# Blending a gate from a difference that GpSimd makes, with new loop orders on four engines

## The diff under test

With t = tanh(z/2), the blend is written as 4*x + (t-1)*(x-n). GpSimd makes x-n in the place of the candidate n (`difference`), one half at a time, on a new semaphore. VectorE multiplies it with t-1 (`blend_cand`) and adds 4*x (`blend`); `blend_x` and its semaphore are gone. The orders of the main loop on TensorE, ScalarE, VectorE and GpSimd are also changed. The declarations of the semaphores are left out here.

```diff
@@ -625,28 +625,28 @@
                 conv_a2(p)
                 kernel_chunk(p, 2)
                 conv_ma(p)
+                if more:
+                    conv1(p + 1, 0)
+                kernel_chunk(p, 3)
                 conv_mc(p)
                 if more:
-                    conv1(p + 1, 0)
+                    conv1(p + 1, 1)
+                turn_y(p - 1, 1)
                 conv_mb(p)
-                kernel_chunk(p, 3)
                 kernel_chunk(p, 4)
                 conv_c1(p)
-                turn_y(p - 1, 1)
-                conv_b1(p)
                 kernel_chunk(p, 5)
                 kernel_chunk(p, 6)
                 conv_c2(p)
-                if more:
-                    conv1(p + 1, 1)
                 neighbours(p, 0)
+                conv_b1(p)
                 kernel_chunk(p, 7)
+                if more:
+                    messages(p + 1, 0)
                 conv_b2(p)
                 if more:
-                    messages(p + 1, 0)
+                    messages(p + 1, 1)
                 neighbours(p, 1)
-                if more:
-                    messages(p + 1, 1)
                 gates(p, 0)
                 if more:
                     turn_rows(p + 1)
@@ -854,53 +854,51 @@
             for p in range(1, NP):
                 more = p + 1 < NP
                 kernel_exp(p, 0)
+                if more:
+                    take_x(p + 1, 0)
+                    take_x(p + 1, 1)
+                gate_z(p - 1, 1)
+                hi_att(p, 0)
                 kernel_exp(p, 1)
-                hi_att(p, 0)
-                gate_z(p - 1, 1)
-                kernel_exp(p, 2)
-                if more:
-                    take_x(p + 1, 0)
-                main_conv(p)
                 candidate(p - 1, 1)
                 hi_att(p, 1)
-                if more:
-                    take_x(p + 1, 1)
+                kernel_exp(p, 2)
+                if more:
+                    take_h1(p + 1, 0)
+                main_conv(p)
+                kernel_exp(p, 3)
                 hi_att(p, 2)
-                kernel_exp(p, 3)
+                if more:
+                    hi_phases(p + 1, 0)
+                    take_h1(p + 1, 1)
+                hi_att(p, 3)
                 kernel_exp(p, 4)
-                if more:
-                    take_h1(p + 1, 0)
-                hi_att(p, 3)
                 normalise(p - 1, 0)
+                kernel_exp(p, 5)
                 hi_att(p, 4)
-                kernel_exp(p, 5)
                 kernel_exp(p, 6)
-                if more:
-                    take_h1(p + 1, 1)
+                normalise(p - 1, 1)
                 hi_att(p, 5)
-                normalise(p - 1, 1)
                 hi_att(p, 6)
+                hi_conv(p, 0)
                 hi_nmp(p, 0)
                 kernel_exp(p, 7)
-                hi_conv(p, 0)
                 hi_att(p, 7)
                 if more:
+                    hi_phases(p + 1, 1)
                     hi_msg(p + 1, 0)
+                    hi_msg(p + 1, 1)
                 hi_nmp(p, 1)
+                hi_conv(p, 1)
+                if more:
+                    hi_phases(p + 1, 2)
                 take_gh(p, 0)
-                hi_conv(p, 1)
-                if more:
-                    hi_msg(p + 1, 1)
-                    hi_phases(p + 1, 1)
                 gate_r(p, 0)
                 gate_z(p, 0)
-                if more:
-                    hi_phases(p + 1, 2)
                 candidate(p, 0)
-                if more:
-                    hi_phases(p + 1, 0)
+                take_gh(p, 1)
+                if more:
                     lhs(p + 1)
-                take_gh(p, 1)
                 gate_r(p, 1)
             gate_z(NP - 1, 1)
             candidate(NP - 1, 1)
@@ -1044,22 +1042,17 @@
                                                op1=ALU.add).then_inc(cand_in_made, 1)
 
 
-            def blend_x(p, h):
+            def blend_cand(p, h):
+                dve.wait_ge(cand_diff_made, half(p, h))
                 dve.wait_ge(tanh_z_made, half(p, h))
-                xs = by_phase(nodes(p, h))
-                nc.vector.scalar_tensor_tensor(out=xs, in0=two(PS_Z[h]), scalar=3.0, in1=xs, op0=ALU.add, op1=ALU.mult
-                                               ).then_inc(x_part_made, 1)
-
-            def blend_cand(p, h):
-                dve.wait_ge(cand_made, half(p, h))
                 nc.vector.scalar_tensor_tensor(out=PS_Z[h], in0=PS_Z[h], scalar=1.0, in1=cand, op0=ALU.subtract,
                                                op1=ALU.mult).then_inc(cand_part_made, 1)
 
             def blend(p, h):
-                dve.wait_ge(x_part_made, half(p, h))
                 dve.wait_ge(cand_part_made, half(p, h))
                 xs = by_phase(nodes(p, h))
-                nc.vector.tensor_tensor(xs, xs, two(PS_Z[h]), ALU.subtract).then_inc(y_made, 1)
+                nc.vector.scalar_tensor_tensor(out=xs, in0=xs, scalar=4.0, in1=two(PS_Z[h]), op0=ALU.mult, op1=ALU.add
+                                               ).then_inc(y_made, 1)
 
             def statistics(p, h):
                 dve.wait_ge(y_turned, half(p, h))
@@ -1175,7 +1168,6 @@
             candidate_in(0, 0)
             rhs(1)
             lo_msg(1, 0)
-            blend_x(0, 0)
             lo_phases(1, 2)
             blend_cand(0, 0)
             lo_phases(1, 0)
@@ -1184,60 +1176,56 @@
 
             for p in range(1, NP):
                 more = p + 1 < NP
+                reset(p - 1, 1)
                 mask_kernel(p, 0)
-                reset(p - 1, 1)
+                candidate_in(p - 1, 1)
+                statistics(p - 1, 0)
                 mask_kernel(p, 1)
-                statistics(p - 1, 0)
-                blend_x(p - 1, 1)
-                candidate_in(p - 1, 1)
+                aggregate(p - 1, 0)
+                lo_att(p, 1)
+                blend_cand(p - 1, 1)
+                blend(p - 1, 1)
                 mask_kernel(p, 2)
-                aggregate(p - 1, 0)
+                mask_kernel(p, 3)
                 take_a(p)
-                blend_cand(p - 1, 1)
-                lo_att(p, 1)
-                blend(p - 1, 1)
+                statistics(p - 1, 1)
+                lo_att(p, 3)
+                mask_kernel(p, 4)
+                aggregate(p - 1, 1)
+                if more:
+                    lo_phases(p + 1, 0)
+                mask_kernel(p, 5)
                 take_c(p)
-                mask_kernel(p, 3)
-                mask_kernel(p, 4)
-                lo_att(p, 3)
-                statistics(p - 1, 1)
-                aggregate(p - 1, 1)
-                mask_kernel(p, 5)
+                mask_kernel(p, 6)
                 sum_conv(p, 0)
-                mask_kernel(p, 6)
                 lo_att(p, 5)
+                lo_conv(p, 0)
+                lo_nmp(p, 0)
+                if more:
+                    take_msg(p + 1, 0)
+                mask_kernel(p, 7)
+                lo_att(p, 7)
+                if more:
+                    take_msg(p + 1, 1)
+                    hi_coord(p + 1)
                 take_b(p)
-                lo_nmp(p, 0)
-                mask_kernel(p, 7)
-                if more:
-                    take_msg(p + 1, 0)
-                lo_att(p, 7)
-                lo_conv(p, 0)
-                if more:
-                    take_msg(p + 1, 1)
+                lo_nmp(p, 1)
                 sum_conv(p, 1)
-                lo_nmp(p, 1)
-                if more:
-                    hi_coord(p + 1)
+                if more:
+                    lo_phases(p + 1, 1)
+                lo_conv(p, 1)
+                if more:
                     lo_msg(p + 1, 0)
-                lo_conv(p, 1)
-                if more:
-                    lo_msg(p + 1, 1)
+                    lo_phases(p + 1, 2)
                 reset(p, 0)
                 candidate_in(p, 0)
-                blend_x(p, 0)
-                if more:
+                if more:
+                    lo_msg(p + 1, 1)
                     rhs(p + 1)
-                    lo_phases(p + 1, 0)
                 blend_cand(p, 0)
-                if more:
-                    lo_phases(p + 1, 2)
                 blend(p, 0)
-                if more:
-                    lo_phases(p + 1, 1)
             reset(NP - 1, 1)
             candidate_in(NP - 1, 1)
-            blend_x(NP - 1, 1)
             blend_cand(NP - 1, 1)
             blend(NP - 1, 1)
             for h in range(2):
@@ -1260,6 +1248,10 @@
                 pool.wait_ge(att_hi_made, chunk(p, c))
                 tt(att_lo[:, k, :], att[:, c // 2 % 2, :], att_hi[:, k, :].bitcast(F32), ALU.subtract
                    ).then_inc(even_att_lo_made, 1)
+
+            def difference(p, h):
+                pool.wait_ge(cand_made, half(p, h))
+                tt(two(cand), by_phase(nodes(p, h)), two(cand), ALU.subtract).then_inc(cand_diff_made, 1)
 
             def add_x(p, h):
                 pool.wait_ge(a_part_made, pair(p))
@@ -1374,26 +1366,30 @@
```

(97 more changed lines are left out.)

## The computation

```python
h = relu(bn1(conv1d(xc, conv1_w)));  h = bn2(conv1d(h, conv2_w, pad=8))      # 17 taps
x_conv = relu(h + xc)
s = x @ w_se.T + b_se                                                        # 3 coordinates
A = exp(-dist(s, s)) * mask
x_nmp = A @ relu(x @ w_msg.T + b_msg)
gi = concat([x_conv, x_nmp]) @ w_ih.T + b_ih;  gh = x @ w_hh.T + b_hh
r = sigmoid(gi_r + gh_r);  z = sigmoid(gi_z + gh_z)
nn_ = tanh(gi_n + r * gh_n)
out = layernorm(x + (1.0 - z) * nn_ + z * x)
```

## The kernel as it stood

| | |
|---|---|
| time, median of 3 runs | 346.28 us (346.11 to 346.29) |
| profiled execution, its own time | 346.89 us |
| its span in the trace | 345.1 us |
| mean granted clock of TensorE | 0.977 |
| TensorE matmul busy | 320.8 us (93%) |
| VectorE busy | 250.7 us (73%) |
| ScalarE busy | 218.4 us (63%) |
| GpSimd busy | 179.4 us (52%) |
| share of TensorE in the chain that ended last | 89% |

### One profiled run, no edit

The page is one execution under the profiler, slowest core; times in us unless marked ns, Lnnn a source line. Parts: engine busy times, 40 slices in busy tenths (PEclk is TensorE's granted clock), DMA queues, the critical chain, the costliest instruction groups (busy, mean ns, idle before and its releaser), DMA issues.

```text
span 345.1 us, 5570 instructions
## 1 busy us (share of the span) xinstructions
PE 320.8 (93%) x1928; PEld 283.8 (82%) x1928; DVE 250.7 (73%) x481; ACT 218.4 (63%) x395; POOL 179.4 (52%) x249
## 2 busy tenths in 40 slices
PE   1669999999999999999999999999999999999961
PEld 1558888998889988899889988899889988898850
DVE  2778987976688657976688757976787757986562
ACT  3368665678476767578467666578566676667333
POOL 4045785187705893187804893177803894146003
PEclk9969999999999999999999999999999999999995
DMA  6700180015300540006300550016300430001001
GB/s 203 315 0 2 54 310 11 0 33 213 123 0 3 209 157 2 0 12 233 122 3 1 190 177 3 0 15 231 122 0 2 151 128 27 2 1 64 0 0 61
DMA packets 11931, 27.42 MB, mean 79 GB/s; under 512 B 896, under 2 KB 9472, under 8 KB 9856
## 3 DMA queue, kind: packets, MB, share of 16 engines
q1 hardware_dynamic: 11904, 27.08, 22.5%
HBM read 22.88 MB, written 4.19 MB: 78 GB/s over the span
## 4 chain that ended last, share of the span: by engine, by line
PE 89%; DVE 5%; ACT 2%; POOL 1%; DMA 1%; issue 1%; SPq 0%; ACTq 0%; POOLq 0%; DVEq 0%
PE ps_ac L404 6%; PE ps_ac L405 6%; PE ps_ac L406 6%; PE ps_b L404 5%; PE ps_b L406 5%; PE ps_b L405 5%; PE ps_acc L404 5%; PE ps_acc L405 5%; PE ps_acc L406 5%; PE ps_ma L404 4%; PE ps_ma L406 4%; PE ps_ma L405 4%; PE ps_dist L459 4%; PE ps_misc L435 4%; PE ps_misc L404 4%; PE ps_misc L406 3%
## 5 line engine op out<-in xcount | busy, mean ns | idle before, releaser
L1261 POOL TENSOR_TENSOR att_lo<-att,att_hi 128x512 fp32r<-128x512 f32 x32 | 42.1, 1317 | 76.5 <-ACT att_hi L725 76.5
L717 ACT ACTIVATE ps_dist<-ps_dist 128x512 f32<-128x512 f32 x64 | 35.6, 586 | 33.8 <-PE ps_dist L459 33.8
L404 PE MATMUL ps_ac<-ph_hi,w_hi 128*128 128x256 f32 x136 | 39.9, 293 | 0.3 <-DVE a_part L990 0.3
L405 PE MATMUL ps_ac<-ph_lo,w_hi 128*128 128x256 f32 x136 | 39.1, 288 | 0.0
L406 PE MATMUL ps_ac<-ph_hi,w_lo 128*128 128x256 f32 x136 | 39.0, 287 | 0.0
L968 DVE TENSOR_TENSOR ps_dist<-ps_dist,mask 128x512 f32<-128x512 f32 x32 | 22.2, 693 | 11.4 <-ACT ps_dist L717 11.4
L404 PE MATMUL ps_b<-ph_hi,w_hi 128*128 128x256 f32 x104 | 30.0, 288 | 0.0
L406 PE MATMUL ps_b<-ph_hi,w_lo 128*128 128x256 f32 x104 | 29.5, 283 | 0.0
L405 PE MATMUL ps_b<-ph_lo,w_hi 128*128 128x256 f32 x104 | 29.4, 283 | 0.0
L404 PEld LDWEIGHTS ps_ac<-ph_hi,w_hi 128*128 128x128 f32 x136 | 26.5, 195 | 1.5 <-issue 0.5
L405 PEld LDWEIGHTS ps_ac<-ph_lo,w_hi 128*128 128x128 f32 x136 | 26.4, 194 | 0.8
(11 more groups left out here) (236 smaller groups left out, 1034.9 us busy)
## 6 DMA issues: line engine op xcount, KB each, us to landing
mask<-in_maskT SPq DMA_DIRECT2D x16, 1024.0 KB, 5.0
out_dram<-staged SPq DMA_DIRECT2D x16, 256.0 KB, 2.2
x<-in_xT SPq DMA_DIRECT2D x5, 512.0 KB, 4.5
staged<-in_xT SPq DMA_DIRECT2D x2, 512.0 KB, 5.5
staged<-in_conv SPq DMA_DIRECT2D x1, 576.0 KB, 6.2
staged<-in_gate SPq DMA_DIRECT2D x1, 576.0 KB, 3.8
x<-in_xT SPq DMA_DIRECT2D x2, 256.0 KB, 3.4
staged<-in_conv SPq DMA_DIRECT2D x1, 512.0 KB, 5.2
```

The lines of the kernel that those rows point to most:

```text
L404: nc.tensor.matmul(dst, lhs_hi, rhs_hi, start=start, stop=False)
L405: nc.tensor.matmul(dst, lhs_hi, rhs_lo, start=False, stop=False)
L717: nc.scalar.activation(ps_dist[:, c % 2, :], ps_dist[:, c % 2, :], ACT.Exp, scale=-1.0).then_inc(kern_made, 1)
L1261: tt(att_lo[:, k, :], att[:, c // 2 % 2, :], att_hi[:, k, :].bitcast(F32), ALU.subtract).then_inc(even_att_lo_made, 1)
```

## Expected

TensorE was taken to set the pace between first batches and last gates, leaving only the end exposed: 346.28 + 1.4 (subtraction and hop) + 0.1 (new orders) = 347.8 us, range 347.2 to 349.2; chance of slower 0.85.

## Measured

The kernel needs nearly the same time, 0.45% more.

The changed kernel is slower. In runs taken beside each other it took 347.37 us (median of 12) against 346.03 us for the kernel before: a ratio of 1.0045, 95% interval 1.0031 to 1.0058, which is 1.6 us (1.1 to 2.0 us) of 346.03 us.

A forecast was written before the change was run, and what follows sets the result against it.

The forecast's parts named there:

- The size, 1.4 us: At the end, after the last candidate: GpSimd's new subtraction, about 1.32 us, and a semaphore hop add 1.4 us together.
- work taken off VectorE buys nothing in the pairs: Between first batches and last gates: dropping a VectorE instruction of about 0.7 us per half gains nothing, TensorE never waits.
- The allowance for the new orders, 0.1 us more in all: Changed loop orders: they can add time if ScalarE and VectorE aren't free at once; 0.1 us allowed in all.
- The doubt: Distance chunk 6 in the loop: comes about 1.9 us after chunk 4, which needs 1.73 us from matmul to mask.
- The strongest rival: First batches: new orders close small waits, at most about 1.4 us, cancelling the end: 346.3 us; chance of same 0.10.

## Afterwards

### Why the prediction was right

The forecast was about 1.5 us slower, nearly all of it at the end. The medians differ by 1.34 us, the ratio gives 1.6 us (1.1 to 2.0 us).

**The main cause: after the last matmul the blend is a chain, and GpSimd's subtraction now stands in it.** Before, VectorE multiplied x by the gate (334.19 to 334.87) while ScalarE made the candidate beside it (from 334.32), and VectorE went on 0.72 us after the candidate began. Now the subtraction (1.29 us) needs the candidate, and the product needs the subtraction, so VectorE goes on after 2.09 us, and TensorE's wait ahead of the last transposes goes from 2.8 to 4.1 us. With the last half alone blended in the old way, the kernel took 346.54 us against 346.65 us of the kernel before, run beside it (ratio 0.9994, 0.9980 to 1.0009); with that one subtraction made twice it took 349.42 us (1.0074). The end, from the last pair's gate on, took 19.34 us before, 20.67 us after and 21.89 us with the second subtraction: 1.33 us for the first subtraction and 1.22 us for the second.

From the sum on, the chain that ended last doesn't go over the last transposes, although TensorE's wait ahead of them shows the same delay. It goes over VectorE's statistics of the first half, which stand behind the blend in VectorE's order: they begin at 336.62 us, although TensorE had turned that half by 332.70 us. They take 0.89 us, and ahead of the blend VectorE sits idle for 2.12 us until the subtraction is done. So part of the loss may hang on that order too; a kernel with these statistics ahead of the blend was not run.

**The size, 1.4 us, came from GpSimd's strided subtraction of the same shape, 1.32 us, and a hop.** It measured 1.33 us: VectorE goes on 1.37 us later (1.29 us of subtraction and a 0.08 us hop from ScalarE, 333.88 to 333.96), and the sum follows the product 0.08 us sooner (0.73 against 0.81 us from start to start). That makes 1.29 us, and the last normalisation also begins 1.29 us later, counted from the last pair's gate; the other 0.04 us are less than the rounding of the spans. VectorE's sum of the same size takes 0.69 us, so GpSimd is about 1.9 times slower at it. The Trainium skill says this of two-input elementwise work too ("GPSIMD Engine Reference", section "3.1 Elementwise — side-by-side cycle accounting": 1.96 times at 2,048 elements); the trace agrees at 512.

**The step "work taken off VectorE buys nothing in the pairs" held.** TensorE was busy for all 39.10 us of a pair's window before and after. With the third VectorE instruction put back into every half and GpSimd's subtraction taken out, in the new orders, the five middle pairs took 195.12 us against 195.10 us.

**The allowance for the new orders, 0.1 us more in all, was small enough but had the wrong sign.** With the new orders and the old blend, the stretches behind the first gate took 0.29 us less than before. The doubt was chunk 6 of the distance kernel, which now comes only four taps and a chunk after chunk 4, whose place it takes. In the trace after, chunk 4 and its mask:

```profile
152.16 0.40 PE L459 MATMUL ps_dist<-dist_rhs,dist_lhs 128*128 128x512 f32 x1
...
152.59 0.58 ACT L717 ACTIVATE ps_dist<-ps_dist 128x512 f32<-128x512 f32 x1 [0.61 <-PE ps_dist L459]
...
153.26 0.69 DVE L966 TENSOR_TENSOR att<-ps_dist,mask 128x512 f32<-128x512 f32 x1 [0.56 <-ACT ps_dist L717]
...
153.84 0.68 PE L459 MATMUL ps_dist<-dist_rhs,dist_lhs 128*128 128x512 f32 x2
...
154.36 0.28 PE L404 MATMUL ps_ac<-ph_hi,w_hi 128*128 128x256 f32 x1
```

The mask ends at 153.95, 1.79 us after the matmul began; the row at 153.84 is chunks 5 and 6, and at the step of 0.23 us between such matmuls chunk 6 is due at about 154.07. It is a tight fit, about 0.1 us: the next matmul begins 0.52 us after chunk 5, against two steps of 0.23 us, so the two chunks cost TensorE about 0.06 us there. All the same a middle pair is 0.07 us shorter than before (195.10 against 195.44 us for five); what in the new orders gives that back was not taken apart.

**What it left out.** The first pair is 0.24 us longer. There the candidate's chain through GpSimd reaches TensorE once more. The stretch to the second pair's gate took 39.29 us with the new blend in the new orders and 38.98 us with the old blend in them, so it is the blend. The timeline after, with the subtraction, the two VectorE instructions of the blend, one of another task between them, and the transposes that wait for the blend:

```profile
58.47 0.69 ACT L772 ACTIVATE staged<-ps_dist,vec 128x512 f32<-128x512 f32 x1
...
59.24 1.53 POOL L1254 TENSOR_TENSOR staged<-x,staged 128x512 f32<-128x512 f32 x1 [3.24 <-ACT staged L772]
...
60.80 0.70 DVE L1048 SCALAR_TENSOR_TENSOR ps_ac<-ps_ac,staged 128x512 f32<-128x512 f32 x1 [1.22 <-POOL staged L1254]
...
61.41 0.97 DVE L979 TENSOR_TENSOR ph_lo<-phases,ph_hi 128x792 fp32r<-128x792 f32 x1
...
62.30 0.68 DVE L1054 SCALAR_TENSOR_TENSOR x<-x,ps_ac 128x512 f32<-128x512 f32 x1
...
63.04 0.66 PE L576 MATMUL ps_acc<-ident,x 128*128 128x128 f32 x4
```

The blend ends at 62.98 and the transposes begin at 63.04. The two chunks ahead of them began at 62.33 and take 0.23 us each, so TensorE was ready at about 62.79 and lost about 0.25 us. The five middle pairs gave 0.34 us back and the last one took 0.09 us more. That these small terms cancel, so that the sum came out at the size of the end alone, is luck. The strongest rival, that the new orders close the small waits of the first batches and so cancel the end, could not have come true: those waits lie at 31.8 to 36.9 us, in the first pair, whose orders the change leaves as they were. They were 0.6, 0.3 and 0.3 us, where the forecast had estimated at most 1.4 us in all, and are 0.7, 0.2 and 0.2 us.

**Two parts of the change must be told apart.** With the old orders and the new blend the kernel took 350.3 us (1.0110, 1.0088 to 1.0132): VectorE waited 10.7 us in all for GpSimd's differences (8.6 us of it in the pairs), the low part of a chunk stood behind that wait, and TensorE behind the low part. With the new orders and the old blend it took 346.43 us (0.9990, 0.9976 to 1.0005). The orders repair what the blend does in the pairs; at the end TensorE has no matmul left that could cover the chain.

### What to carry to other kernels

When one engine is busy without a gap, a saving on another engine is worth nothing there, and a new link in a dependence chain costs only where that chain is bare: look at the fill and the drain of the pipeline first, and sum those. An instruction that already runs beside another on the chain is free; to replace it with one that must stand in the chain, on a slower engine, is a loss even though the instruction count falls. For the last round of a loop, a form with a shorter chain can be kept apart from the form of the body: with the old blend in the last half alone, the loss was gone.

### What the runs showed of the hardware

GpSimd and VectorE hold each other up in some of these rows. VectorE's copy of the coordinates (`hi_coord`, 128x48, SBUF to SBUF) has a mean of 246 ns in the kernel before and 746 ns after, 4.0 us over its eight. In the new orders six of the eight fall beside GpSimd's subtractions in `phases`; with the old blend in the new orders the mean is 749 ns, so this comes from the orders. The timeline before, then after:

```profile
130.68 0.18 DVE L932 CAST rows<-msg_sum 128x48 fp32r<-128x48 f32 x1
```

```profile
125.49 1.33 POOL L341 TENSOR_TENSOR phases<-phases 128x528 f32<-128x528 f32 x1
...
126.03 0.84 DVE L930 CAST rows<-msg_sum 128x48 fp32r<-128x48 f32 x1
```

It ends at 126.87, 0.05 us after GpSimd's instruction; the other five end 0.04 or 0.05 us after theirs. A longer VectorE instruction shows it too, in the run with the new blend in the old orders:

```profile
176.26 1.32 POOL L1257 TENSOR_TENSOR staged<-x,staged 128x512 f32<-128x512 f32 x1 [3.45 <-ACT staged L772]
...
176.97 1.45 DVE L981 TENSOR_TENSOR ph_lo<-phases,ph_hi 128x792 fp32r<-128x792 f32 x1 [0.53 <-ACT ph_hi L691]
...
179.06 0.97 DVE L981 TENSOR_TENSOR ph_lo<-phases,ph_hi 128x792 fp32r<-128x792 f32 x1
```

This subtraction of two SBUF tensors takes 0.97 us alone and 1.45 us when it begins 0.61 us before GpSimd's ends. Where VectorE's begins first, GpSimd's is the longer one: in the first pair of the changed kernel its subtraction took 1.53 us beside such an instruction, against a median of 1.31 us. A small one shows it in a middle pair of the changed kernel:

```profile
154.16 0.95 DVE L979 TENSOR_TENSOR ph_lo<-phases,ph_hi 128x792 fp32r<-128x792 f32 x1
154.32 0.85 POOL L1317 TENSOR_TENSOR var<-mean_var,eps 128x4 f32<-128x4 f32 x1 [0.32 <-DVE mean_var L1068]
```

GpSimd's `var` takes 0.20 us where no such instruction runs beside it. Here it takes 0.85 us and ends 0.06 us after VectorE's. So in these rows the instruction that begins second is the one that is held: it takes longer by somewhat less than the overlap (0.48 us for 0.61 us, 0.22 us for 0.34 us), and a small one ends just behind the first.

The Trainium skill ("GPSIMD Engine Reference", section "1. Specifications") says that GpSimd shares SBUF interfaces with VectorE and names instructions of two SBUF inputs and a 2-port mode; the rows agree on the first and give it a size, and which mode the copy ran in no run here shows. TensorE didn't wait for any of this in the middle pairs of the changed kernel.

The stretch up to the first pair's gate, the same code in all six profiles, took 54.41 to 55.53 us. Most of the spread is there early: the first matmul in the trace began at 6.52 to 7.30 us, and the first transposes of the coordinates at 19.47 to 20.41 us. From 20 to 30 us the mean granted clock of TensorE was 0.81 in the shortest and 0.72 to 0.78 in the others, a mixture of its two levels (1.2 and 2.4 GHz), but most of the spread had come about by then; its cause stays open. Two profiled spans therefore can't be compared to the microsecond here, and stretches behind the start can.
